# Three fp16 passes for probabilities times values, and a new order of VectorE's work in a fused transformer block

### Which function is being tuned?

```python
Q = jnp.einsum('btc,ncd->btnd', x, W_Q) + b_Q
K = jnp.einsum('btc,ncd->btnd', x, W_K) + b_K
V = jnp.einsum('btc,ncd->btnd', x, W_V) + b_V
Q = _apply_rope(Q, cos, sin)      # r1 = x1*cos - x2*sin, r2 = x1*sin + x2*cos
K = _apply_rope(K, cos, sin)
scores = jnp.einsum('bqnd,bknd->bnqk', Q, K) / math.sqrt(d_head)
scores = jnp.where(causal[None, None], scores, -jnp.inf)
probs = jax.nn.softmax(scores, axis=-1)
z = jnp.einsum('bnqk,bknd->bqnd', probs, V)
out = jnp.einsum('bqnd,ndm->bqm', z, W_O) + b_O
```

### What does the change do?

Values and transposed probabilities are kept as two fp16 halves each, and their product takes three fp16 passes. ScalarE moves the high halves out of PSUM, and VectorE subtracts them from what is in PSUM to get the low halves; a bank is free only after that. The probability transposes stand in the middle of K's first projection, after two of its four blocks. VectorE's multiplications of Q's first half stand between the maxima and the exponentials' end, and its side work stands behind those of Q's second half. GpSimd does all four sums of Q, VectorE all four of K; before, each did two of Q and two of K.

```diff
         rotated = sb("rotated", [P, 2, 2, TILE], F32)
-        v = sb("v", [P, TT, 2 * DH], F32)
+        v_hi, v_lo = sb("v_hi", [P, TT, 2 * DH], F16), sb("v_lo", [P, TT, 2 * DH], F16)
...
-        probs_t = sb("probs_t", [P, 2, TT, P], F32)
+        pt_hi, pt_lo = sb("pt_hi", [P, 2, TT, P], F16), sb("pt_lo", [P, 2, TT, P], F16)
         top, low_top = sb("top", [P, SEQS], F32), sb("low_top", [P, SEQS], F32)
...
                 tile(t, t == NT - 1)
+
+        def sum_up(eng, w):
+
+            low, high = slice(0, HALF), slice(HALF, P)
+            eng.tensor_tensor(rotated[low, w, 0, :], products[low, w, 0, :], products[low, w, 2, :], ALU.subtract)
+            eng.tensor_tensor(rotated[high, w, 0, :], products[low, w, 1, :], products[low, w, 3, :], ALU.add)
+            eng.tensor_tensor(rotated[low, w, 1, :], products[high, w, 0, :], products[high, w, 2, :], ALU.subtract)
+            return eng.tensor_tensor(rotated[high, w, 1, :], products[high, w, 1, :], products[high, w, 3, :], ALU.add)
...
                     return
-                for w in range(2):
-                    banks.wait_moved(pool, s.runs_proj, ("qk"[w], 1))
-                    pool.tensor_tensor(rotated[0:HALF, w, 0, :], products[0:HALF, w, 0, :], products[0:HALF, w, 2, :], ALU.subtract)
-                    pool.tensor_tensor(rotated[HALF:P, w, 1, :], products[HALF:P, w, 1, :], products[HALF:P, w, 3, :],
-                                       ALU.add).then_inc(pool_rotated, 1)
+                banks.wait_moved(pool, s.runs_proj, ("q", 1))
+                sum_up(pool, 0).then_inc(pool_rotated, 1)
...
-            def project(s, w, half, turned=False):
+            def project(s, w, half, turned=False, blocks=range(KD)):
                 unit = ("qk"[w], half)
-                banks.wait_room(pe, s.runs_proj, unit)
+                if 0 in blocks:
+                    banks.wait_room(pe, s.runs_proj, unit)
                 pair = s.next_pair
...
                 left = [(hqk_hi[:, w * KD + k, cols], hqk_lo[:, w * KD + k, cols]) for k in range(KD)]
-                for k in range(KD):
+                for k in blocks:
                     if turned:
...
                     last = three_passes(pe, psum_of(unit), left[k:k + 1], xt[k:k + 1], first=(k == 0), final=(k == KD - 1))
-                banks.fills(last, unit)
+                if KD - 1 in blocks:
+                    banks.fills(last, unit)
...
                 if s.att:
-                    pe.wait_ge(rotated_done, s.a * 2 + 2)
-                    pe.wait_ge(pool_rotated, s.a * 2 + 2)
+                    pe.wait_ge(rotated_done, s.a + 1)
+                    pe.wait_ge(pool_rotated, s.a + 1)
                     if not s.proj:
...
                     project(s, 0, 1)
-                    project(s, 1, 0)
+                    project(s, 1, 0, blocks=range(0, 2))
                 else:
...
                 if s.proj:
+                    project(s, 1, 0, blocks=range(2, KD))
                     project(s, 1, 1)
...
                         for i in range(TT):
-                            last = pe.matmul(psum_of(unit)[:, i * P:(i + 1) * P], v[:, i, h * DH:(h + 1) * DH], probs_t[:, h, i, :],
-                                             start=True, stop=True)
+                            d = slice(h * DH, (h + 1) * DH)
+                            last = three_passes(pe, psum_of(unit)[:, i * P:(i + 1) * P], [(v_hi[:, i, d], v_lo[:, i, d])],
+                                                [(pt_hi[:, h, i, :], pt_lo[:, h, i, :])])
                         banks.fills(last, unit)
...
                         turned = psum_of(s.probs)[keys, :].rearrange("p (i h q) -> p h i q", h=2, q=S)
-                        last = act.activation(probs_t[keys, :, :, keys], turned, ACT.Copy)
-                    banks.moves(last, s.probs)
+                        last = act.activation(pt_hi[keys, :, :, keys], turned, ACT.Copy)
+                    last.then_inc(pt_hi_done, 1)
                     for h in range(2):
...
                         banks.wait_filled(act, s.runs_proj, unit)
-                        banks.moves(act.activation(v[:, 2 * half:2 * half + 2, :].rearrange("p i d -> p (i d)"), psum_of(unit), ACT.Copy,
-                                                   scale=AS / (XS * WS)), unit)
+                        act.activation(v_hi[:, 2 * half:2 * half + 2, :].rearrange("p i d -> p (i d)"), psum_of(unit), ACT.Copy,
+                                       scale=AS / (XS * WS)).then_inc(v_hi_done, 1)
                 if s.pair == WO_STEP - 1:
...
-            dve.memset(probs_t[:, :, :, :], 0.0).then_inc(zeros_set, 1)
+            dve.memset(pt_hi[:, :, :, :], 0.0)
+            dve.memset(pt_lo[:, :, :, :], 0.0).then_inc(zeros_set, 1)
...
-            def rotate(s, w):
-                for half, (first, second) in enumerate((((cos, 0), (sin, 1)), ((sin, 2), (cos, 3)))):
-                    unit = ("qk"[w], half)
-                    banks.wait_filled(dve, s.runs_proj, unit)
-                    for tab, slot in (first, second):
-                        last = dve.scalar_tensor_tensor(by_sequence(products[:, w, slot, :]), by_sequence(psum_of(unit)),
-                                                        bias[:, w, half, s.next_pair:s.next_pair + 1], table(tab), ALU.add, ALU.mult)
-                    banks.moves(last, unit)
-                banks.wait_moved(dve, s.runs_proj, ("qk"[w], 1))
-
-                low, high = slice(0, HALF), slice(HALF, P)
-                dve.tensor_tensor(rotated[high, w, 0, :], products[low, w, 1, :], products[low, w, 3, :], ALU.add)
-                dve.tensor_tensor(rotated[low, w, 1, :], products[high, w, 0, :], products[high, w, 2, :],
-                                  ALU.subtract).then_inc(rotated_done, 1)
-
-            def while_exponentials_run(s):
+            def multiply(s, w, half):
+                unit = ("qk"[w], half)
+                banks.wait_filled(dve, s.runs_proj, unit)
+                for tab, slot in (((cos, 0), (sin, 1)), ((sin, 2), (cos, 3)))[half]:
+                    last = dve.scalar_tensor_tensor(by_sequence(products[:, w, slot, :]), by_sequence(psum_of(unit)),
+                                                    bias[:, w, half, s.next_pair:s.next_pair + 1], table(tab), ALU.add, ALU.mult)
+                banks.moves(last, unit)
+
+            def low_values(a, half):
+                unit = ("v", half)
+                dve.wait_ge(v_hi_done, 2 * a + half + 1)
+                at = slice(2 * half, 2 * half + 2)
+                banks.moves(dve.scalar_tensor_tensor(v_lo[:, at, :].rearrange("p i d -> p (i d)"), psum_of(unit), AS / (XS * WS),
+                                                     v_hi[:, at, :].rearrange("p i d -> p (i d)"), ALU.mult, ALU.subtract), unit)
+
+            def low_probs(s):
+                dve.wait_ge(pt_hi_done, s.a + 1)
+                for n in range(2):
+                    keys = slice(n * S, (n + 1) * S)
+                    turned = psum_of(s.probs)[keys, :].rearrange("p (i h q) -> p h i q", h=2, q=S)
+                    last = dve.tensor_tensor(pt_lo[keys, :, :, keys], turned, pt_hi[keys, :, :, keys], ALU.subtract)
+                banks.moves(last, s.probs)
+
+            def side_work(s):
                 if s.pair in (1, 2, 3) and not s.last_tile:
...
                     dve.tensor_scalar(low_top[:, :], top[:, :], -HEAD_SCALE, None, ALU.mult).then_inc(low_top_ready, 1)
-                    while_exponentials_run(s)
+                    low_values(s.a, 1)
+                if s.proj:
+                    multiply(s, 0, 0)
+                if s.att:
                     dve.wait_ge(exp_done, s.a + 1)
...
                 if s.proj:
-                    rotate(s, 0)
-                    rotate(s, 1)
+                    multiply(s, 0, 1)
+                if s.att:
+                    side_work(s)
+                    low_probs(s)
+                if s.proj:
+                    multiply(s, 1, 0)
+                    multiply(s, 1, 1)
+                    banks.wait_moved(dve, s.runs_proj, ("k", 1))
+                    sum_up(dve, 1).then_inc(rotated_done, 1)
                 if s.att:
...
                                                              z_hi[:, h, :], ALU.add, ALU.subtract), (s.z, h))
+                if s.proj:
+                    low_values(s.a + 1, 0)
```

More of the change, by code:

```diff
@@ L810, in heads_phase @@
         rotated_done, pool_rotated = sem("rotated_done"), sem("pool_rotated")
+        v_hi_done, pt_hi_done = sem("v_hi_done"), sem("pt_hi_done")
         low_top_ready, exp_done, inv_done, probs_ready = sem("low_top_ready"), sem("exp_done"), sem("inv_done"), sem("probs_ready")
```

### What did one profiled run look like?

How to read it: one execution, slowest core, us unless ns; L and a number is a source line. 1 busy time by engine, 2 the same in 40 slices (tenths; PEclk the granted TensorE clock), 3 DMA queues, 4 the chain that set the end, 5 groups by cost and what they waited for, 6 DMA issues and landing times. The chain is left out here.

```text
span 1425.6 us, 23392 instructions
## 1 busy us (share of the span) xinstructions
PE 1357.8 (95%) x8964; PEld 792.5 (56%) x8964; DVE 976.7 (69%) x2176; ACT 507.8 (36%) x1249; POOL 429.1 (30%) x302
## 2 busy tenths in 40 slices
PE   8999999958999999999999999999699999999998
PEld 6666666425666666666667666654244434343433
DVE  6444444447887788778877778727698596969693
ACT  3222223322333333333333333310001474838281
POOL 0000000003333233333333333320323291919192
PEclk9999999988999999999999999999899999999999
DMA  8555555332001100101010000277831000000000
GB/s 327 212 207 210 206 195 198 148 107 74 16 31 60 60 31 31 60 16 60 31 60 31 31 25 22 89 219 173 201 123 60 1 1 30 0 30 0 29 1 30
DMA packets 59451, 122.42 MB, mean 86 GB/s; under 512 B 4312, under 2 KB 37720, under 8 KB 52696
## 3 DMA queue, kind: packets, MB, share of 16 engines
q1 hardware_dynamic: 59080, 118.19, 24.3%
q10 hardware_dynamic: 272, 2.88, 0.9%
HBM read 95.89 MB, written 25.17 MB: 85 GB/s over the span
## 5 line engine op out<-in xcount | busy, mean ns | idle before, releaser
L925 POOL TENSOR_TENSOR hd_rotated<-hd_products 64x512 f32<-64x512 f32 x64 | 113.0, 1766 | 708.1 <-DVE hd_products L1109 708.1
L184 PE MATMUL psum<-hd_xt_hi,hqk_hi 128*128 128x512 f16 x512 | 194.8, 381 | 1.6 <-DVE hd_xt_lo L1083 1.6
L185 PE MATMUL psum<-hd_xt_lo,hqk_hi 128*128 128x512 f16 x512 | 194.4, 380 | 0.0
L186 PE MATMUL psum<-hd_xt_hi,hqk_lo 128*128 128x512 f16 x512 | 194.3, 379 | 0.0
L1429 POOL TENSOR_TENSOR ff_part<-ff_part 128x512 f32<-128x512 f32 x88 | 127.7, 1467 | 107.2 <-DVE ff_part L1556 106.8
L184 PE MATMUL psum<-hd_wv_hi,hd_xt_hi 128*128 128x256 f16 x512 | 140.3, 274 | 5.2 <-DVE hd_wv_lo L1088 5.2
L1458 PE MATMUL psum<-ff_xt_hi,gu 128*128 128x512 f16 x352 | 133.9, 380 | 9.1 <-DVE w_rows L1594 3.3
L185 PE MATMUL psum<-hd_wv_lo,hd_xt_hi 128*128 128x256 f16 x512 | 140.2, 274 | 0.0
L186 PE MATMUL psum<-hd_wv_hi,hd_xt_lo 128*128 128x256 f16 x512 | 140.1, 274 | 0.0
L1459 PE MATMUL psum<-ff_xt_lo,gu 128*128 128x512 f16 x352 | 133.4, 379 | 0.0
L1556 DVE SCALAR_TENSOR_TENSOR ff_part<-psum,gu_scale,ff_part 128x512 f32<-128x512 f32 x176 | 119.7, 737 | 6.3 <-ACT ff_part L1506 3.6
(11 more groups left out here) (170 smaller groups left out, 2789.8 us busy)
## 6 DMA issues: line engine op xcount, KB each, us to landing
xa_kv_t<-in_ctx_t_dram SPq DMA_DIRECT2D x16, 1024.0 KB, 5.7
xa_kv<-in_ctx_dram SPq DMA_DIRECT2D x16, 1024.0 KB, 4.8
w_rows<-in_head_weights_dram SPq DMA_DIRECT2D x12, 1024.0 KB, 7.9
z_scratch<-hd_z_hi SPq DMA_DIRECT2D x32, 256.0 KB, 2.2
z_scratch<-hd_z_lo SPq DMA_DIRECT2D x32, 256.0 KB, 2.5
w_rows<-z_scratch SPq DMA_DIRECT2D x8, 1024.0 KB, 8.4
hqk_lo<-z_scratch SPq DMA_DIRECT2D x8, 1024.0 KB, 8.2
xn<-in_x_dram SPq DMA_DIRECT2D x8, 512.0 KB, 3.5
```

Of the source, the lines that this page charges most:

```text
L184: pe.matmul(out, lh, rh, start=(first and i == 0), stop=False)
L185: pe.matmul(out, lh, rl, start=False, stop=False)
L186: last = pe.matmul(out, ll, rh, start=False, stop=(final and i == k - 1))
L925: pool.tensor_tensor(rotated[0:HALF, w, 0, :], products[0:HALF, w, 0, :], products[0:HALF, w, 2, :], ALU.subtract)
```

### How long did it take before?

| what | value |
|---|---|
| time, median of 3 (lowest to highest) | 1428.65 us (1428.62 to 1429.87) |
| the profiled execution: time, span | 1427.44 us, 1425.6 us |
| busy share of the span | TensorE 95%, VectorE 69%, ScalarE 36%, GpSimd 30% |
| mean of one weight load of 128x128 fp16, TensorE's projections | 98 ns |
| from one start to the next, fp16 passes of 256 and of 512 columns (timeline) | 0.109 us, 0.215 us |
| VectorE, low half of the output weights, 128x2048 | 2283 ns each |
| VectorE, layernorm statistics, 128x512 | 678 ns each |

### Faster or slower?

The kernel now needs 0.87% more time.

| | before | after |
|---|---|---|
| time, median (lowest to highest) | 1428.63 us (1425.41 to 1429.87) | 1441.17 us (1439.07 to 1442.07) |
| span of the profiled execution | 1425.6 us | 1437.3 us |

The ratio is 1.0087, with a 95% interval of 1.0069 to 1.0104: slower by 12.5 us.

What follows compares the result with a forecast made beforehand. TensorE was taken to bound the heads stage. From 1428.7 us, 10.9 us gained by the fp16 passes and 4 us lost to late low probabilities were said to give 1421.5 us, between 1412 and 1442.

Steps and rivals of the forecast that it cites:

- TensorE's own stream sets the heads stage: Heads stage: TensorE busy in all 580 us, so a microsecond a step on it moves the end by 32 us.
- The gain from the fp16 passes: Probabilities times values: 24 fp16 passes at 0.060 us take 1.44 us for 1.78, 10.9 us less in all.
- the rival by which these loads would show: Weight loads of 98 ns not hidden behind 128 columns: about 1451 us, some 1440 if half shows; chance 0.22 together.
- the loss in the steps in which VectorE also has side work: In 13 steps with layernorm or output weights, low halves of probabilities come about 0.3 us late: 4 us lost.
- the rival in which half of the weight load shows: Half of each pass's 98 ns weight load isn't hidden: some 1440 us; chance 0.22 together with the full-load case.

### Why was the prediction wrong?

The forecast was 1421.5 us, 7 us faster than before; the kernel became 12.5 us slower. The main cause of the slowdown: the change put VectorE's layernorm parts under GpSimd's four sums of Q. VectorE's instructions were held until the GpSimd sum in progress ended (0.17 us became 1.26 on four elements a partition, 0.54 became 1.25 us on average on 512; the inverse root as a whole 6.65 us for 2.55), the low halves of the probabilities came up to 4.1 us late, and TensorE, which sets the time of this stage, stood still for 19.0 us in nine steps; around the end of four of these waits its clock fell to half and cost about 9 us more. With GpSimd's sums held back until the layernorm part was over, and nothing else changed, the kernel took 1417.4 us where it took 1428.1 before the change and 1441.2 with it.

- That TensorE's own stream sets the heads stage was right: behind the very first step, every step without layernorm became 0.45 us shorter (19.01 to 18.56 us in most), and the products gave back 0.44 us.
- The gain from the fp16 passes was put at 10.9 us, with 0.060 us a pass. A pass takes 0.056 us, 24 take 1.34 for 1.78 us, and 32 steps give 14.2 us. The weight load of 98 ns in the records does not show up behind 128 columns: each load runs beside the passes before it. So the rival by which these loads would show and the kernel would take 1440 to 1451 us was wrong in its mechanism, although the time came out in its range. That 1441.2 us also lies inside the stated range of 1412 to 1442 us is luck: the passes became cheaper than forecast, and the time was lost elsewhere. The Trainium skill, page "TensorE: Matmul & The Clock Gate", section "Back-to-back issue gap", gives both 81 ns sustained and about 56 ns (N/2.4 + 2.5 ns) for a single gap of 128 columns; this trace, with a new weight load for each pass, has the latter.
- The step that failed was the loss in the steps in which VectorE also has side work (layernorm or output weights). The low halves of the probabilities were put "late by about 0.3 us: 4 us lost" in 13 steps. The loss measured 28.0 us, in nine, the cost of the lower clock included. The prediction added the side work at the lengths it had where it stood before, in a time when GpSimd was idle. It had read from the trace that a sum of VectorE beside GpSimd goes from 0.69 to 1.67 us, but applied this to K's sums alone. Those were hardly hurt: only the first of the four, in the four steps with the output weights, went from 0.68 to 1.54 us, and TensorE did not wait for it. The new neighbours of GpSimd's sums were the layernorm instructions. Of this term, 0.3 us was right only for step 1, whose statistics GpSimd doesn't stretch; the four steps with the output weights lost nothing. With GpSimd's sums held back the waits were 1.6 us in all, at most 0.3 us each: that is the size the prediction had in mind, and the term failed by GpSimd's part.
- Nor did the prediction count what a wait of TensorE costs beyond its length. With products that nobody reads placed in the waits of the changed kernel, the clock stayed full and the kernel took 1432.4 us, 9 us less. In the changed kernel the granted clock was 0.51 of full, its lower level of 1.2 GHz, in the 7 us that hold the end of a 4.1 us wait and what follows; passes of 256 columns of V's projection there start 0.21 us apart, not 0.11.
- The place of the side work as such was no fault: with it moved back between the maxima and the end of the exponentials, the kernel took 1419.4 us, no different from the 1417.4 us with GpSimd's sums held back, within the intervals.
- Two sums of the prediction are slightly off: 1428.7 us less the 10.9 us gained and plus the 4 us lost is 1421.8 us, not 1421.5, and the rival in which half of the weight load shows (0.29 us more a step, and the 4 us lost) comes to 1441.8 us, not some 1440. Neither changes the account.

The sum by what was measured: 28.0 us lost in the layernorm steps, less 14.2 us gained, is 13.8 us slower; the medians differ by 12.5 us, and the two profiled spans, in which the heads stage began 2.0 us earlier after the change, by 11.7 us.

### What carries over to other kernels?

When work is moved in time on VectorE, list which GpSimd instructions run at the new time, and read from the trace how each kind of instruction fares beside one: a chain of tiny dependent instructions suffers most, as each may wait for a whole GpSimd instruction. A wait on the engine that sets the time can cost more than its length, because its clock can fall: look at the granted clock of the stretch behind it. A time that agrees with a forecast rival doesn't show its mechanism; here a weight load and a stalled layernorm would have given nearly the same total.

### What did the runs show of the hardware?

VectorE and GpSimd held each other up until the instruction in progress ended. Which one waited depended on which began first, as far as the starts can be told apart. When the low half of the output weights (two inputs in SBUF) began first, it kept its 2.28 us and GpSimd's sum stretched from 1.26 to 3.24 us (timeline, after):

```profile
425.20 2.28 DVE L1145 SCALAR_TENSOR_TENSOR wo_lo<-w_rows,wo_hi 128x2048 f16<-128x2048 f32 x1
425.36 3.24 POOL L867 TENSOR_TENSOR hd_rotated<-hd_products 64x512 f32<-64x512 f32 x1 [15.08 <-DVE hd_products L1119]
```

Instructions of VectorE that read PSUM and at most one input in SBUF (the products at 0.75 us, the low probabilities at 1.39 us for two) and the layernorm statistics (678 ns) were not held up. The Trainium skill, page "SBUF — State Buffer", section "Who interferes with whom", calls the shared port pair of the two engines an exclusive lock. By it, an instruction of VectorE with two SBUF inputs contends with a GpSimd instruction that reads SBUF, and so does one in a 2-port mode, which `tensor_scalar` can enter; whoever issues first has the pair for the whole instruction. The trace agrees, with 1.26 us for a `tensor_scalar` of 0.17 us alone, and 1.12 us for an instruction with two SBUF inputs of 0.16 us alone.

A wait of 2.06 us in step 3 was followed by the lower clock in tile 1 (V's passes 0.21 us apart, step 22.45 us) and not in tiles 0 and 2 (20.8 us); what decides that stays open. All three waits of 3.9 to 4.1 us in step 2 were followed by it: the 24 passes behind them took 2.51 us, not 1.34.
